# Spreading the routing weights of two expert mixtures with one 41-row matmul a block

**Trace summary.** One profiled execution on the slowest core, in us unless ns is written; L12 is line 12 of the kernel. 1 busy time (PEld: TensorE's weight loads), 2 busy tenths in 40 slices (PEclk: granted clock), 3 DMA queues, 4 the chain that ended last, 5 costly groups with the idle time before them and its releaser, 6 DMA issues. The chain is left out here.

```text
span 1376.4 us, 27058 instructions
## 1 busy us (share of the span) xinstructions
PE 1218.5 (89%) x9590; PEld 1046.8 (76%) x9590; DVE 917.0 (67%) x1895; ACT 738.8 (54%) x1256; POOL 530.6 (39%) x549
## 2 busy tenths in 40 slices
PE   4669999999999999999999569959999999957797
PEld 3438888888887888888888467848888888855686
DVE  5847888878778778888865854345665665543533
ACT  4636666576665766666564215434555555532542
POOL 2636353643636446354550425322212222200351
PEclk9869999999999999999999788979999999988799
DMA  4031111011110101110000600031111111005000
GB/s 149 1 90 46 45 46 46 6 40 45 45 45 23 65 2 45 45 40 5 0 1 1 219 0 1 0 97 47 31 45 45 32 42 45 1 10 201 1 1 14
DMA packets 34205, 57.13 MB, mean 42 GB/s; under 512 B 2802, under 2 KB 29794, under 8 KB 33634
## 3 DMA queue, kind: packets, MB, share of 16 engines
q1 hardware_dynamic: 34146, 56.35, 12.5%
HBM read 55.89 MB, written 0.46 MB: 41 GB/s over the span
## 5 line engine op out<-in xcount | busy, mean ns | idle before, releaser
L710 POOL TENSOR_TENSOR att_sq<-att_work,att_sq 128x500 fp32r<-128x500 f32 x96 | 127.2, 1325 | 177.0 <-DVE att_sq L608 177.0
L715 POOL TENSOR_TENSOR att_k<-att_work,att_k 128x500 fp32r<-128x500 f32 x96 | 129.8, 1352 | 159.1 <-DVE att_k L616 159.1
L97 PE MATMUL att_csum<-att_pT,att_cn 125*128 125x448 f32 x384 | 155.1, 404 | 1.3 <-DVE att_pT L654 0.4
L532 ACT ACTIVATE att_pr<-att_pr,att_nmx 112x1500 f32<-112x1500 f32 (+1 forms) x96 | 108.6, 1131 | 67.6 <-DVE att_nmx L645 67.6
L1466 POOL TENSOR_TENSOR kvs_ct<-kvs_raw,kvs_ct 128x1000 fp32r<-128x1000 f32 x24 | 56.4, 2352 | 224.1 <-ACT kvs_ct L1344 224.1
L99 PE MATMUL att_csum<-att_pT,att_cn 125*128 125x448 f32 x384 | 140.1, 365 | 0.0
L98 PE MATMUL att_csum<-att_pT,att_cn 125*128 125x448 f32 x384 | 139.5, 363 | 0.0
L654 DVE TENSOR_TENSOR att_pT<-att_ring,att_pT 125x448 fp32r<-125x448 f32 x192 | 118.4, 617 | 22.5 <-ACT att_pT L548 22.3
L642 DVE TENSOR_SCALAR_CACHE_REDUCE att_pr<-att_ring 112x500 f32<-112x500 f32 x192 | 120.7, 675 | 4.0 <-PE att_ring L99 2.3
L462 PEld LDWEIGHTS att_ring<-all_ident,att_pr 112*125 112x125 f32 x768 | 110.1, 189 | 14.3 <-ACT att_pr L532 2.2
L1285 PE MATMUL kvs_feat<-kvs_f,kvs_ks 128*125 128x256 f32 x768 | 112.1, 285 | 7.2 <-DVE kvs_kp L1434 5.6
(11 more groups left out here) (252 smaller groups left out, 3309.3 us busy)
## 6 DMA issues: line engine op xcount, KB each, us to landing
att_raw_n<-in_ctx SPq DMA_DIRECT2D x16, 750.0 KB
kvs_raw<-in_ctxT SPq DMA_DIRECT2D x24, 500.0 KB, 3.6
attention_raw_t<-in_ctxT SPq DMA_DIRECT2D x7, 1500.0 KB, 6.2
w_gate<-in_gate SPq DMA_DIRECT2D x1, 2112.0 KB, 8.6
w_up<-in_up SPq DMA_DIRECT2D x1, 2112.0 KB, 13.2
qry_raw<-in_wq SPq DMA_DIRECT2D x4, 512.0 KB, 5.7
wo_raw<-in_wo SPq DMA_DIRECT2D x4, 512.0 KB, 6.1
w_down<-in_down SPq DMA_DIRECT2D x1, 2048.0 KB, 18.3
```

Source lines behind the costliest of these rows:

```text
L97: nc.tensor.matmul(out, w_lo, x_hi, start=start, stop=False, skip_group_check=True)
L532: nc.scalar.activation(pr[:, j, keys], pr[:, j, keys], ACT.Exp, scale=-1.0, bias=nmx[:, j:j + 1], accum_out=z[:, 4 * u + j, c:c + 1]).then ...
L710: nc.gpsimd.tensor_tensor(sq[1][:, i % 2, :], work[:, i % 2, :], sq[0][:, i % 2, :].bitcast(F32), ALU.subtract).then_inc(sq_lo, 1)
L715: nc.gpsimd.tensor_tensor(k[1][x], work[:, i % 2, :], k[0][x].bitcast(F32), ALU.subtract).then_inc(k_lo, 1)
```

**Timings so far.**

| | before |
|---|---|
| time, median of 3 runs | 1384.92 us (1380.15 to 1387.37) |
| time of the profiled execution | 1378.8 us |
| its span | 1376.4 us |
| TensorE busy | 1218.5 us (89%) |
| VectorE busy | 917.0 us (67%) |
| ScalarE busy | 738.8 us (54%) |
| GpSimd busy | 530.6 us (39%) |

**Computes.**

```python
comb = comb.at[jnp.arange(T)[:, None], topk_idx].add(topk_w)
g = jax.nn.silu(jnp.einsum('td,edh->teh', x, w_gate)) * jnp.einsum('td,edh->teh', x, w_up)
routed = jnp.einsum('teh,ehd,te->td', g, w_down, comb)
shared = jax.nn.silu(x @ sw_gate) * (x @ sw_up) @ sw_down
out = (routed + shared).reshape(b, s, d)
...
top_v = top_v / top_v.sum(axis=-1, keepdims=True)
combine = (jax.nn.one_hot(top_i, E, dtype=top_v.dtype) * top_v[..., None]).sum(axis=1)
...
out = out + jax.nn.sigmoid(x @ shared_gate_w.T) * shared
```

**Patch.**

`member` and `combT` get 41 partitions. Partitions 0 to 8 hold the high part of the weights, 32 to 40 the low part, and `member` stands in both places; the partitions between are set to zero by GpSimd. The spread is one matmul over 41 partitions. ScalarE copies `member` twice.

```diff
+LO = 32
...
-        member = p.sb("member", [E + 1, weights.units], F32R)
-        combT = [p.sb(f"combT{i}", [E + 1, NTOK], F32R) for i in range(2)]
+        member = p.sb("member", [LO + E + 1, weights.units], F32R)
+        combT = p.sb("combT", [LO + E + 1, NTOK], F32R)
...
                 if n == 0:
                     pe.wait_ge(comb_lo, 1)
-                    pe.wait_ge(member_r, 1)
+                    pe.wait_ge(member_r, 2)
                 wait(pe, scaled, n - 1)
-                for half in (1, 0):
-                    last = nc.tensor.matmul(scale[0:size(n), n % 2, 0:NTOK], member[:, n * 128:n * 128 + size(n)],
-                                            combT[half][:], start=(half == 1), stop=(half == 0))
-                last.then_inc(scale_done, 1)
+                nc.tensor.matmul(scale[0:size(n), n % 2, 0:NTOK], member[:, n * 128:n * 128 + size(n)], combT[:],
+                                 start=True, stop=True).then_inc(scale_done, 1)
...
             act.wait_ge(weights.member_done, 3)
-            nc.scalar.activation(member[:], weights.member[:], ACT.Copy).then_inc(member_r, 1)
+            act.wait_ge(halves_set, 2)
+            for lo in (0, LO):
+                nc.scalar.activation(member[lo:lo + E + 1], weights.member[:], ACT.Copy).then_inc(member_r, 1)
...
-                    nc.scalar.activation(combT[0][:], scale[0:E + 1, 1, 0:NTOK], ACT.Copy).then_inc(comb_hi, 1)
+                    nc.scalar.activation(combT[0:E + 1], scale[0:E + 1, 1, 0:NTOK], ACT.Copy).then_inc(comb_hi, 1)
...
         def _(pool):
+            nc.gpsimd.memset(member[:].bitcast(F32), 0.0).then_inc(halves_set, 1)
+            nc.gpsimd.memset(combT[:].bitcast(F32), 0.0).then_inc(halves_set, 1)
             for n in range(blocks):
...
-                    nc.vector.tensor_tensor(combT[1][:], scale[0:E + 1, 1, 0:NTOK], combT[0][:].bitcast(F32),
-                                            ALU.subtract).then_inc(comb_lo, 1)
+                    nc.vector.tensor_tensor(combT[LO:LO + E + 1], scale[0:E + 1, 1, 0:NTOK],
+                                            combT[0:E + 1].bitcast(F32), ALU.subtract).then_inc(comb_lo, 1)
```

More of the change, by code:

```diff
@@ L973, in mixture @@
             "lg_done", "route_step", "gates_done", "silu_done", "hid_done", "down_done", "added", "act_step"))
-        member_r, comb_turned, comb_hi, comb_lo = (p.sem(s) for s in (
-            "member_rounded", "comb_turned", "comb_hi", "comb_lo"))
+        member_r, comb_turned, comb_hi, comb_lo, halves_set = (p.sem(s) for s in (
+            "member_rounded", "comb_turned", "comb_hi", "comb_lo", "halves_set"))
         scale_done, scaled, hid_hi, hid_lo, w_hi, w_lo = (p.sem(s) for s in (
```

**Predicted.** The prediction took TensorE to bound the kernel in both expert mixtures. An 8 us spread gain less 1.5 us of set-up gave 6.5 us off 1384.92, so 1378.4 us, range 1373.5 to 1383.0.

**Effect.** About level: a run takes 0.45% less time than it did.

Over 18 runs each, the changed kernel took 1375.53 us in the median (1369.37 to 1379.17), the kernel before 1379.88 us (1376.06 to 1387.42). The ratio is 0.9955, with a 95% interval of 0.9937 to 0.9972: faster by 0.45%, about 6 us. It goes by the means of the same runs (1380.72 and 1374.44 us, 6.3 us apart); the two medians are only 4.35 us apart, a ratio of 0.9968, which is inside the interval. The span of the profiled execution fell from 1376.4 to 1369.8 us.

What follows compares the result with a forecast made beforehand.

Steps and rivals of the forecast that it cites:

- That TensorE bounds the loops: Both expert mixtures: once the loop runs, TensorE goes from gate and up matmuls through spread to down projection without waiting.
- That 41 rows cost no more than 9: Spread matmul: 41 contracted rows expected to cost no more than 9, since the 128-row matmuls beside them are no slower.
- The gain a block, "0.29, and at the least 0.20": Spread in each block: halving the 0.59 us pair gives back about 0.29 us, at the least 0.20 us.
- All but two or three of the 31 blocks: Both mixtures, 14 and 17 blocks: all but two or three at the end lie on the path; gain taken as 8 us.
- The set-up, "1.5 us in all": Mixture starts: GpSimd work shifted onto VectorE's routing steps plus a ScalarE near tie cost 0.5 to 1 us a mixture.
- the one microsecond foreseen: Mixture starts: memsets of about 2.3 us on GpSimd make block 0's low halves about a microsecond late.
- hidden behind the routing: Mixture starts: TensorE's first matmuls come late too, but TensorE later waits for VectorE's routing chain anyway.
- a near tie that costs: ScalarE: the second copy, 1.95 us, moves block 1's SiLU by about 1.4 us, which nearly fits before its reader.
- The sum: Whole kernel: 8 us gain less 1.5 us set-up gives 6.5 us off 1384.92, so 1378.4 us.

**Why the prediction was right, and where two of its terms were off.**

The main cause of the faster kernel is one matmul less in each of the 31 blocks of the two mixtures, where TensorE is the bound. With that alone (one 9-row matmul in place of two, without the zeroed tiles and the second copy) the two mixtures took 157.1 us, with the whole change 157.2, and before 162.9. With the whole set-up but the old pair of matmuls they took 163.0 us. The measured ratio is 0.9955 (0.9937 to 0.9972), so about 6 us. With the 41-row matmul issued twice in the changed kernel, the loops were 5.46 us longer than with it once: so much is the matmul itself. The other 0.35 us of the loops' 5.8 lie in the second mixture, where every other block took 0.06 us more with the routing weights in two tiles than in one. The cause of that stays open.

**That TensorE bounds the loops: right.** A matmul removed shortened them by 2.47 and 3.34 us. With the 41-row matmul issued twice they were 58.97 and 72.59 us long, against 58.97 and 72.94 before.

**That 41 rows cost no more than 9: right.** A lone 41-row matmul and a lone 9-row one each held TensorE 0.40 us, the pairs 0.60 and 0.59. The weight loads took 183 ns at 41 rows and 181 ns at 9. The Trainium skill, "TensorE: Matmul & The Clock Gate", section "LDWEIGHTS (loading the stationary operand)", says that the load's time goes by the columns and not by the rows; the trace agrees in that. By the formula in that section of the Trainium skill an estimate for 128 columns is 107 ns. The records here are 181 to 184 ns long, but they overlap: the second load of the pair starts 0.11 us after the first, and that agrees with the estimate.

**The gain a block, "0.29, and at the least 0.20": the step that failed.** The pair took 0.59 us and I halved it. That takes the extra time of the pair for a cost of each matmul. It is paid once a block: ordinary matmuls start 0.20 us apart, the spread starts 0.30 us after the last of them, and the down projection 0.40 us after a lone spread or 0.59 us after a pair. So the second matmul adds only about the ordinary 0.20 us. The bound that the forecast called the least was the value.

The rows one by one show where the extra time lies. Kernel before, TensorE and its weight loads (PEld), the pair, and then the passage from the down projection to the next gate:

```profile
1308.64 0.47 PE L1021 MATMUL moe_scale<-moe_combT,moe_member 9*128 9x448 f32 x1
1308.64 0.18 PEld L1021 LDWEIGHTS moe_scale<-moe_combT,moe_member 9*128 9x128 f32 x1 [0.31 <-issue]
1308.74 0.18 PEld L1021 LDWEIGHTS moe_scale<-moe_combT,moe_member 9*128 9x128 f32 x1
1308.95 0.35 PE L1021 MATMUL moe_scale<-moe_combT,moe_member 9*128 9x448 f32 x1
...
1310.63 0.28 PE L99 MATMUL moe_down<-moe_wd,moe_hid 128*112 128x256 f32 x1
1310.64 0.19 PEld L97 LDWEIGHTS moe_gate<-linear_xn,moe_wide 128*128 128x128 f32 x1
1310.75 0.37 PE L97 MATMUL moe_gate<-linear_xn,moe_wide 128*128 128x448 f32 x1
```

The first spread matmul starts together with its weight load, and the second 0.31 us later; the down projection follows the second after 0.28 us (at 1309.23). The first gate matmul, which keeps the 128 rows, has its load 0.11 us ahead of it and starts 0.12 us after the down matmul before it, the ordinary distance of 256 columns, although the code has a wait for other engines there as well. So the rows point to the change in the number of rows, and not to the waits in the code, as what costs the extra 0.3 us; no run varied the two apart.

All but two or three of the 31 blocks were counted. In fact two spreads in each mixture, four in all, bring nothing. 27 x 0.20 is 5.4 us, and the loops gave 5.8; the forecast had 8. At the end of each mixture two spreads lie beside the chain from VectorE to ScalarE and back: in the second mixture the third spread from the end starts 3.32 us ahead of the down projection that waits for that chain before, and 3.33 us after, though two matmuls are gone between them.

**The set-up, "1.5 us in all": too high, and the second step that was off.** The forecast had two memsets on GpSimd that delay its work into VectorE's routing, and a second copy on ScalarE that nearly delays VectorE. Together they cost 0.15 us in the changed kernel (-0.25 in the first mixture, +0.40 in the second), and 0.2 us with the old pair of matmuls. The memsets did what was foreseen: alone they cost 0.15 and 0.45 us, because GpSimd's subtractions of block 0 came onto VectorE's first routing steps (one took 0.36 and 0.65 us in place of 0.19). They made those subtractions start 1.7 us later, not the one microsecond foreseen; TensorE's first gate matmul came only 0.4 and 0.7 us later, and this was hidden behind the routing, as foreseen. The second copy of `member` on ScalarE was taken for a near tie that costs; alone it made the starts 0.41 and 0.06 us shorter, and the sums of the two, -0.26 and +0.39 us, are what both together measured. It delays ScalarE's copies for block 2 by some 1.7 us, GpSimd's subtractions come later with them, and two VectorE routing steps in the first mixture take 0.23 and 0.42 us in place of 0.69 and 0.86. The Trainium skill, "SBUF — State Buffer", section "Who interferes with whom", says that a VectorE instruction with two inputs in SBUF contends with a GpSimd instruction that reads SBUF, and a reduction does not. The trace agrees: the two steps have two inputs and took longer beside GpSimd, and the reduction behind those two steps took 0.42 us with GpSimd busy and 0.42 us without.

**The sum.** Forecast 8 - 1.5 = 6.5 us off, measured 0.45% or about 6 us: the two errors, 2.2 us too much gain and about 1.3 us too much cost, mostly cancel. That the total came out closer than its terms was luck. The forecast of 1378.4 us was 2.9 us above the 1375.53 us measured: the kernel before took 5.0 us less beside it (1379.88 us in 18 runs) than in the three runs known beforehand (1384.92 us), and the gain between the medians was 4.35 us, 2.2 us less than forecast.

**What to carry to other kernels.**

When a group of small matmuls stands between large ones, read the distances ahead of, inside and behind the group one by one; here the extra time was paid once for the group, and taking one matmul out of it saved only the ordinary distance. Two short contractions of the same stationary matrix that add up can be stacked on different partitions of one matmul: here one of 41 rows took the time of one of 9. Work added to an engine that is not the bound can even shorten the chain, if it moves another engine's traffic off it: look at what it delays, not only at how long it is.

**What the runs showed that I had not expected.**

- A visit of TensorE to few-row matmuls among 128-row ones costs about 0.3 us beyond the ordinary distances of 0.20, at 9 rows and at 41. With one matmul it is 0.10 ahead of it and 0.20 behind (0.30 and 0.40 us in place of 0.20). With two it is the same sum, otherwise divided: 0.30 ahead, 0.31 between them and 0.28 behind. On top of this the first down matmul behind a spread takes 0.21 us to the next, where the others take 0.12; with one spread or two, so the change gains nothing there.
- Of seven profiled executions, the part outside the mixtures, where the code is the same in all, took between 1210.9 and 1219.1 us. A change of 6 us shows more clearly in the lengths of the stretches that it touches than in the time of the kernel: the sums of the mixtures of the two kernels with two spread matmuls a block and the whole set-up were 163.04 and 162.65 us, and most of the difference of 0.39 us is the 0.35 us of the second loop told above.
